# VectorE normalises the first two batches and adds late pairs of chunks; seven half tiles for eight

## What was changed

At the start VectorE normalises batches 0 and 1 and makes the low parts of their q and k, in place of GpSimd; GpSimd adds the bias of both in step -2. The loads of x are all issued by SyncE. The statistics of later batches are spread otherwise, six of them into steps 0 to 5, and the routing constants are made in step -1. ScalarE issues its first stack loads after the middle part of batch 1. The list of tiles has seven half tiles, and the last expert's lists are rounded otherwise, with two more small operations in the table. In the post stage the ring has seven places; GpSimd sums all 16 pairs, but adds only those of the first eight chunks; VectorE adds the other eight, behind post chunks 3 to 7. The last chunk is finished and stored in two halves.

```diff
-    X_GROUPS = [(-3, 0, 1), (-3, 1, 2), (-3, 2, 6), (-3, 6, 10), (-3, 10, 18), (2, 18, 20), (4, 20, 22),
-                (6, 22, 24), (8, 24, 26), (10, 26, 28), (12, 28, 30), (14, 30, B)]
+    X_GROUPS = [(-3, 0, 1), (-3, 1, 2), (-3, 2, 6), (-3, 6, 10), (-3, 10, 18), (6, 18, 20), (8, 20, 22),
+                (10, 22, 24), (12, 24, 26), (14, 26, 28), (16, 28, 30), (18, 30, B)]
     WIDEST = max(last - first for _, first, last in X_GROUPS)
 
-    RAMP_STATS = {(-3, 8): (0, 1)}
-    RAMP_STATS.update({(-2, h): (h - 1,) for h in range(3, 9)})
-    RAMP_STATS.update({(-2, h): (h - 2,) for h in range(10, 14)})
-    RAMP_STATS.update({(-1, h): (h + 2,) for h in range(10, H)})
+    RAMP_STATS = {(-3, 8): (0, 1), (-2, 3): (2, 3), (-2, 10): (4,), (-2, 12): (5, 6, 7),
+                  (-1, 10): (8,), (-1, 13): (9, 10, 11)}
+    RAMP_STATS.update({(t, 10): (t + 12,) for t in range(6)})
+
+    RAMP = 2
+    RAMP_LO = {(-2, 11): 0, (-1, 11): 1}
...
-    BIG, SMALL = TOP_K * T // TILE, E
+    BIG, SMALL = TOP_K * T // TILE, E - 1
...
-    R = 3
+    R = 7
...
+    LATE_BEHIND = {3: (0,), 4: (1, 2), 5: (3,), 6: (4, 5), 7: (6, 7)}
+
+    def whole(k):
+        return SUMS[k] < PRE
+
+    def late_before_own(n):
+        return next(r for r, taken in LATE_BEHIND.items() if n in taken) <= n + 1
...
-        return j % 5 == 4
+        return j % 5 == 3 and j > 3
 
     def entry_of(j):
-        return BIG + j // 5 if small(j) else j - j // 5
+        return BIG + j // 5 - 1 if small(j) else j - max(0, (j - 4) // 5)
...
-        parts_in = row_place[:, 0:R * TOP_K * Q * D].rearrange("p (n r b q d) -> p n r b q d", n=R, r=TOP_K, b=2, q=QB)
+
+
+        NEAR = 3
+        FAR = R - NEAR
+        PAIR = TOP_K * Q * D
+        near_parts = row_place[:, 0:NEAR * PAIR].rearrange("p (n r b q d) -> p n r b q d", n=NEAR, r=TOP_K, b=2, q=QB)
+        far_parts = place[:, 0:FAR * PAIR].rearrange("p (n r b q d) -> p n r b q d", n=FAR, r=TOP_K, b=2, q=QB)
+
+        def parts_in(k, r):
+            n = k % R
+            return near_parts[:, n, r, :, :, :] if n < NEAR else far_parts[:, n - NEAR, r, :, :, :]
...
+        ps_last = s_bank[0][:, :].rearrange("p (q d) -> p q d", d=D)
...
+            load_group(sp, 2)
             sp.dma_start(bo_sb[:, :], bo.rearrange("(a n) -> a n", a=1).broadcast_to([P, D])).then_inc(consts_loaded, 16)
             for w, src in ((wv_sb, wv), (wo_sb, wo), (router_sb, router_w)):
                 sp.dma_start(w[:, :], src).then_inc(consts_loaded, 16)
+            for n in range(3, 5):
+                load_group(sp, n)
...
+            for k in range(R):
+                load_parts(k)
+            for stored, loaded in ((0, 7), (None, 9), (2, None), (1, 8), (4, 11), (3, 10), (5, 12), (6, 13), (8, 15), (7, 14),
+                                   (10, None), (9, None), (12, None), (11, None), (14, None), (13, None)):
+                if stored is not None:
+                    store(stored)
+                if loaded is not None:
+                    load_parts(loaded)
+            for n in range(2):
+                store_half(n)
+            sp.wait_ge(out_stored, 16 * (CHUNKS + 1))
...
+                add_bias(b)
+
+            def add_bias(b):
+                if b < RAMP:
                     pool.wait_ge(consts_loaded, 16 * 4)
+                    pool.wait_ge(xn1_ready, b + 1)
                 pool.tensor_tensor(x1_all[:, b, :, :], x1_all[:, b, :, :],
                                    bo_sb[:, :].unsqueeze(1).broadcast_to([P, QB, D]), ALU.add).then_inc(xb_ready, 1)
...
+                if t == -2:
                     pool.memset(k_place[:, PLACES_AT_ONCE:], TWO_ONES).then_inc(rows_filled[1], 1)
+                    for b in range(RAMP):
+                        add_bias(b)
...
-                both = parts_in[:, k % R, 0, :, :, :]
-                pool.tensor_tensor(flat(both), flat(both), flat(parts_in[:, k % R, 1, :, :, :]),
+                pool.tensor_tensor(flat(parts_in(k, 0)), flat(parts_in(k, 0)), flat(parts_in(k, 1)),
                                    ALU.add).then_inc(pair_summed, 1)
-                wait(pool, pair_summed, k + 1)
-                c = SUMS[k]
-                wait(pool, y_kept, (c if c < PRE else TILES + c) + 1)
-                pool.tensor_tensor(flat(x1_chunk(c)), flat(x1_chunk(c)), flat(both), ALU.add).then_inc(sum_ready, 1)
+                if whole(k):
+                    c = SUMS[k]
+                    wait(pool, pair_summed, k + 1)
+                    wait(pool, y_kept, c + 1)
+                    pool.tensor_tensor(flat(x1_chunk(c)), flat(x1_chunk(c)), flat(parts_in(k, 0)),
+                                       ALU.add).then_inc(early_added, 1)
...
+                to = ps_y(b) if b < ALL - 1 or q < Q // 2 else ps_last
                 for f in range(FC):
-                    last = pe.matmul(ps_y(b)[:, q, :], hid[b % V][:, f, q * P:(q + 1) * P],
+                    last = pe.matmul(to[:, q, :], hid[b % V][:, f, q * P:(q + 1) * P],
                                      proj_sb[:, f, :] if j is None else proj[:, j % V, f, :],
                                      start=f == 0, stop=f == FC - 1, skip_group_check=True)
+                if b == ALL - 1 and q == Q // 2 - 1:
+                    last.then_inc(half_done, 1)
...
-            act.wait_ge(x_loaded[0], 16)
-            for n in range(2, 5):
-                load_group(act, n)
...
-                    if t == -1 and h == ACT_AT["qk_hi"] + 1:
+                    if t == -1 and h == ACT_AT["qk_mid"] + 1:
...
+            def norm_first(b):
+                dve.wait_ge(rstd1_ready, b + 1)
+                for q in range(QB):
+                    last = dve.tensor_scalar(xn1[:, b, q, :], x1_all[:, b, q, :], mv1[:, b, q, 0:1], rstd1[:, b, q:q + 1],
+                                             ALU.subtract, ALU.mult)
+                last.then_inc(xn1_ready, 1)
+
+            def low_first(b):
+                dve.wait_ge(qk_mid_ready, b + 1)
+                dve.tensor_tensor(qk_parts[:, b % 2, 2, :, :], qk_rest[:, :, :],
+                                  qk_parts[:, b % 2, 1, :, :], ALU.subtract).then_inc(qk_lo_ready, 1)
...
-                table_link(dve.tensor_reduce(sums[0][:, 0, PAD:], over[:, :, :].rearrange("p e (m a) -> p e m a", a=2)[:, :, :, 1],
-                                             AX.X, ALU.add))
+                halves = over[:, :, :].rearrange("p e (m a) -> p e m a", a=2)
+                table_link(dve.tensor_reduce(sums[0][:, 0, PAD:PAD + E - 1], halves[:, 0:E - 1, :, 1], AX.X, ALU.add))
+                table_link(dve.tensor_reduce(sums[0][:, 0, PAD + E - 1:], halves[:, E - 1:E, :, 0], AX.X, ALU.add))
...
+                table_link(dve.tensor_tensor(ends[:, 1, PAD + E - 1:], ends[:, 1, PAD + E - 1:],
+                                             ends[:, 1, PAD + E - 2:PAD + E - 1], ALU.max))
...
+            def add_late(n):
+                k = SUMS.index(PRE + n)
+                wait(dve, pair_summed, k + 1)
+                if not late_before_own(n):
+                    dve.wait_ge(y_kept, PRE + TILES + n + 1)
+                c = PRE + n
+                dve.tensor_tensor(flat(x1_chunk(c)), flat(x1_chunk(c)), flat(parts_in(k, 0)), ALU.add).then_inc(late_added, 1)
+
+            def finish_half(n):
+                c = CHUNKS - 1
+                dve.wait_ge(half_done if n == 0 else y_done, 1 if n == 0 else ALL)
+                rows_of = slice(n * QB, (n + 1) * QB)
+                dve.tensor_tensor(x1_chunk(c)[:, n, :, :], (ps_last if n else ps_y(ALL - 1))[:, rows_of, :],
+                                  x1_chunk(c)[:, n, :, :], ALU.add).then_inc(half_kept, 1)
...
-                if t == 0:
-                    route_constants()
...
+                    if (t, h) == (FIRST, 9):
+                        norm_first(0)
+                        dve.memset(k_place[:, 0:PLACES_AT_ONCE], TWO_ONES).then_inc(rows_filled[0], 1)
+                        norm_first(1)
+                    if (t, h) in RAMP_LO:
+                        low_first(RAMP_LO[t, h])
+                    if (t, h) == (-1, 12):
+                        route_constants()
...
+                for n in LATE_BEHIND.get(b - PRE - TILES, ()):
+                    add_late(n)
                 finish(b - 1)
                 mark_steps(routed(b), 2)
-            finish(ALL - 1)
+            dve.wait_ge(late_added, POST)
+            for n in range(2):
+                finish_half(n)
```

More of the change, by code:

```diff
@@ L93, in build, with kind_before @@
             SUMS.append(PRE + n)
+    LATE_BEHIND = {3: (0,), 4: (1, 2), 5: (3,), 6: (4, 5), 7: (6, 7)}
[3 more added lines that the diff above has]
+        return next(r for r, taken in LATE_BEHIND.items() if n in taken) <= n + 1
+    def kind_before(k):
+        return sum(whole(i) == whole(k) for i in range(k))
     def shared_use(t, name):
@@ L390, in build @@
         pair_summed = sem("pair_summed")
-        sum_ready = sem("sum_ready")
+        early_added = sem("early_added")
```

(48 more changed lines are left out.)

## The program it belongs to

```python
x = L0_attn_x                                 # 32 batches x 256 rows x 128, float32
x = x + attention(layernorm(x), wq, wk, wv, wo, bo)   # 16 heads of depth 8, softmax over 256
x = x + ffn(layernorm(x), router_w, w_fc, w_proj, shared_fc, shared_proj)

def ffn(x):                                   # 8192 rows
    probs = softmax(flat @ router_w.T)
    topk_p, topk_i = top_k(probs, 2)          # 2 of 8 experts for each row
    combine = topk_p / sum(topk_p), put at topk_i
    for e in range(8):                        # d_ff = 512
        out += square(relu(flat @ w_fc[e].T)) @ w_proj[e].T * combine[:, e:e+1]
    return out + square(relu(flat @ shared_fc.T)) @ shared_proj.T
```

## The kernel as it stood

| what | value |
|---|---|
| median of 3 runs | 868.3 us |
| the profiled execution, its own time | 869.97 us |
| its span in the trace | 867.9 us |
| granted TensorE clock, mean | 0.992 |
| busy in the span | PE 94%, DVE 82%, ACT 64%, POOL 57% |
| busy from 806 to 859 us (53 us) | PE 52.90, DVE 35.38, ACT 22.30, POOL 44.02 |
| share of the chain that ended last | PE 82%, DVE 10%, POOL 2% |
| VectorE's casts of routing constants (L1373 to L1378) | 25.25 to 27.64 us |
| TensorE's first scores (L791) | 24.26 us |
| GpSimd's first sum of a pair (L737) | 820.93 us |
| TensorE's last matmul ends | near 858.9 us |

### Its profile

One profiled execution on the slowest core, in us unless ns is written; L12 is line 12 of the kernel. 1 busy time (PEld: TensorE's weight loads), 2 busy tenths in 40 slices (PEclk: granted clock), 3 DMA queues, 4 the chain that ended last, 5 costly groups with the idle time before them and its releaser, 6 DMA issues.

```text
span 867.9 us, 22367 instructions
## 1 busy us (share of the span) xinstructions
PE 819.1 (94%) x7600; PEld 555.5 (64%) x7600; DVE 714.8 (82%) x1806; ACT 558.0 (64%) x1164; POOL 492.3 (57%) x608
## 2 busy tenths in 40 slices
PE   2688999999999999999999997999999999999995
PEld 1233454454545555555444566899999999999995
DVE  5878999999999999999998657777777778777672
ACT  1147888888888888898888643454545545454441
POOL 6222426245676667776657774235645655564698
PEclk9999999999999999999999999999999999999998
DMA  5675545646564655556451112436555555553387
GB/s 161 145 161 125 125 112 125 147 109 150 124 157 126 138 138 125 152 127 157 127 139 52 44 40 74 143 113 180 157 170 166 178 165 159 173 162 118 104 278 232
DMA packets 108287, 120.97 MB, mean 139 GB/s; under 512 B 13008, under 2 KB 82960, under 8 KB 108176
## 3 DMA queue, kind: packets, MB, share of 16 engines
q1 hardware_dynamic: 96304, 98.29, 44.0%
q0 software_dynamic: 8704, 18.37, 6.1%
q10 hardware_dynamic: 3168, 2.88, 1.1%
HBM read 69.60 MB, written 49.10 MB: 137 GB/s over the span
## 4 chain that ended last, share of the span: by engine, by line
PE 82%; DVE 10%; issue 3%; POOL 2%; DMA 1%; ACT 1%; SPq 0%; POOLq 0%; DVEq 0%
PE ps_o L825 14%; PE ps_s L791 14%; PE ps_s L960 11%; PE ps_turn L976 7%; PE ps_o L976 7%; PE ps_st L976 6%; DVE neg_max L1265 4%; PE ps_st L960 4%; PE ps_st L814 3%; PE ps_shared L778 3%; PE ps_turn L765 2%; PE ps_turn L769 2%; PE ps_shared L937 2%; PE ps_turn L837 2%; PE ps_shared L860 2%
## 5 line engine op out<-in xcount | busy, mean ns | idle before, releaser
L1265 DVE TENSOR_REDUCE neg_max<-ps_s 128x2 f32<-128x512 f32 x512 | 336.7, 678 | 24.6 <-PE ps_s L791 20.3
L1052 ACT ACTIVATE prob_place<-ps_st 128x512 f32<-128x512 f32 x512 | 293.3, 602 | 52.8 <-PE ps_st L814 47.9
L728 POOL DMA_INDIRECT pair_rows<-y_place,mark_row x144 | 138.3, 960 | 126.2 <-DVE mark_row L1498 65.3
L791 PE MATMUL ps_s<-k_place,place 48*128 48x256 bf16 x1024 | 183.3, 283 | 18.6 <-DVE neg_max L1265 10.8
L814 PE MATMUL ps_st<-place,k_place 51*128 51x256 bf16 x1024 | 180.5, 276 | 0.2
L1124 ACT ACTIVATE k_place<-prob_place 128x512 f32<-128x512 f32 (+1 forms) x148 | 84.4, 597 | 107.8 <-DVE prob_place L1474 106.1
L654 POOL DMA_INDIRECT slot_rows<-row_place,choice_row x128 | 126.4, 987 | 46.8 <-issue 35.2
L825 PE MATMUL ps_o<-prob_place,v_aug 128*32 128x256 f32 x2048 | 144.7, 390 | 0.0
L791 PEld LDWEIGHTS ps_s<-k_place,place 48*128 48x128 bf16 x1024 | 66.4, 95 | 122.3 <-issue 57.1
L1474 DVE TENSOR_SCALAR prob_place<-ps_s 128x512 f32<-128x512 f32 (+1 forms) x165 | 105.9, 650 | 9.9 <-ACT k_place L1124 2.0
L960 PE MATMUL ps_s<-xT_parts,fc_parts 128*128 128x512 f32 (+1 forms) x360 | 84.5, 379 | 0.0
(11 more groups left out here) (177 smaller groups left out, 1418.3 us busy)
## 6 DMA issues: line engine op xcount, KB each, us to landing
k_parts<-qk_place SPq DMA_DIRECT2D x93, 128.0 KB
place<-q_parts SPq DMA_DIRECT2D x62, 192.0 KB, 3.7
k_place<-k_parts SPq DMA_DIRECT2D x62, 192.0 KB, 4.3
place<-in_w_fc SPq DMA_DIRECT2D x40, 256.0 KB, 3.2
place<-in_w_proj SPq DMA_DIRECT2D x40, 256.0 KB, 3.0
place<-slot_rows SPq DMA_DIRECT2D x32, 272.0 KB, 2.9
row_place<-pair_rows SPq DMA_DIRECT2D x32, 256.0 KB, 3.3
q_parts<-qk_place SPq DMA_DIRECT2D x32, 192.0 KB
```

The costliest lines, as they stand in the source:

```text
L728: pool.indirect_dma_start(out=pair_rows, out_offset=bass.IndirectOffsetOnAxis(mark_row[:, j % V, q:q + 1], 0), in_=y[:, j % V, q, :], in_o ...
L791: done = pe.matmul(ps_s[S_BANK[h]][:, q, :], q_stack[part, b % U, h // 2, q * P:(q + 1) * P], k_stack[part, b % U, h // 2, :], start=True, ...
L1052: act.activation(probs[:, other(h) % 8, :, :], ps_st[h % 2][:, :, :], ACT.Exp, scale=SCALE).then_inc(exp_done, 1)
L1265: dve.tensor_reduce(neg_max[:, b % 2, :, h], ps_s[S_BANK[h]][:, :, :], AX.X, ALU.max, negate=True).then_inc(max_done, 1)
```

## Measured

Change in run time: -1.5%.

| | before | after |
|---|---|---|
| median | 868.96 us (868.24 to 870.29, 4 runs) | 856.52 us (854.50 to 856.67, 4 runs) |
| span of the profiled execution | 867.9 us | 852.4 us |
| TensorE's first post chunk begins | 806.20 us | 796.18 us |
| TensorE's last matmul ends | 858.90 us | 849.80 us |
| behind it until the span ends | 9.0 us | 2.6 us |

The ratio is 0.985 with a 95% interval of 0.9829 to 0.987: 12.4 us less by the medians, where 11.0 were forecast.

A forecast was written before the change was run, and what follows sets the result against it. TensorE was taken to bound the feed-forward part, a chain through several engines the start, GpSimd the very end. 3.2 + 3.4 - 0.4 + 5.3 - 0.5 = 11.0 us: 868.3 becomes 857.3 us, between 853.5 and 861.5.

The forecast's parts named there:

- End: Kernel's end: without eight adds GpSimd finishes some 5 us before TensorE; 9.0 us behind the last matmul become 3.7, gaining 5.3.
- what stands behind the last matmul: Very end: the last half chunk's add, about 0.4 us, and its store, together 3.7 us after TensorE's last matmul.
- Price on VectorE: Post stage: VectorE pays eight adds, has 17 us idle, but additions stretch beside GpSimd; 0.5 us allowed for TensorE's delay.
- The strongest way to a slower kernel: Post chunks bound by VectorE grow 1.7 us or more, 13.6 over eight, start's gain lost: about 873 us; slower 0.02.
- Half tile: Tile stage: one half tile costs TensorE 3.4 us, all on the path; extra table operations give back about 0.4 us.
- Start: Kernel's start: q and k parts about 4 us sooner; 4.0 us less 0.8 for six statistics in steps 0 to 5: 3.2.

## Review

### Why the prediction was right, and which of its terms were off

The main cause of the outcome is the end of the kernel, which gave 6.4 us. Before, GpSimd had 32 additions of about 1.3 us to do behind the routed tiles, and the span ended 9.0 us after TensorE's last matmul; with eight adds on VectorE, a ring of seven and the last chunk in halves it ends 2.6 us after it. This part alone took the time from 869.66 to 863.3 us, 6.4 of the change's 12.4 us. The start alone gave 4.5 us (865.21), the half tile alone 2.2 us (867.5). The three add up to 13.0 us, against 12.4 for all of them in one kernel. Each has an interval of about 3 us, so within that they are independent.

The larger ring and the eight adds were not run apart. The trace of the kernel before bounds what the ring could have given there without them. From the start of GpSimd's first sum to the end of its last add (view by windows: TensorE, weight loads, VectorE, ScalarE, GpSimd busy, granted clock, DMA share, GB/s):

```profile
820.93:864.60 43.67, 37.97 (x277) 35.25 (x275) 24.69 (x32) 14.57 (x26) 42.29 (x32) 0.96 0.84 266
```

GpSimd was busy for 42.29 of these 43.67 us, so with all 32 additions left to it about 1.4 us were to be had by earlier loads, an estimate from this row. The rest of the gain is the adds taken off it and, as the next list shows, the halves.

The forecast was 11.0 us less, 857.3 us; the time is 856.52. Its terms, one by one:

- End, forecast 5.3 us with 0.5 us given back by TensorE. GpSimd did leave the end, as forecast. The term that was mis-sized is what stands behind the last matmul: forecast 3.7 us, measured 2.6. The forecast took the store of before, 3.3 us, for the last half chunk; it took 2.15 us. With the halves undone 3.45 us stood behind the last matmul, 2.6 of them the store of the whole chunk behind its add. So about 0.7 us of the error was there for a whole chunk too, and why that store is shorter than before is open; halving is worth about 0.85 us in the trace. In the times it was 1.2 us (857.74 against 856.52), not clear of the spread.
- Price on VectorE, forecast 0.5 us for TensorE. The post stage on TensorE, from its first matmul to the last, grew from 52.7 to 53.6 us, 0.9 us; with the post stage changed alone it grew to 53.2, the 0.5 us of the forecast. VectorE's adds were forecast to stretch beside GpSimd, and most do: 1.76 us, and 0.68 where GpSimd is done. The view of the instructions on that line shows it (shortest, median and longest in ns):

```profile
L1574 DVE TENSOR_TENSOR x_all<-x_all,row_place x4: 678/1758/1772, 817.7 to 846.1; 128x512 f32<-128x512 f32 x4
...
L790 POOL TENSOR_TENSOR row_place<-row_place x8: 1272/1290/1733, 810.2 to 844.3; 128x512 f32<-128x512 f32 x8
```

  GpSimd's sums stretch too, from 1.27 to 1.73 us here and 1.74 in other places of the ring. The Trainium skill, SBUF — State Buffer, section "SBUF: two separate sides", says of an operation of VectorE with two SBUF inputs and one of GpSimd that reads SBUF that whichever starts first gets the pair of ports for the whole instruction and the other blocks. The trace agrees in kind: both stretch only while the other engine runs, and neither takes as much as both durations together (0.68 and 1.27 us). The strongest way to a slower kernel, each post chunk bound by VectorE and 1.7 us longer, did not come: VectorE's busy time in the 54 us of the post stage was 45.5 us, against 35.4 in 53 us before, and TensorE waited for others at two places only, 0.2 us until 832.67 us for VectorE's low part and 0.4 us until 845.96 us for ScalarE's square. That square was late because VectorE, at its adds until 841.87 us, was late with what it squares:

```profile
832.67 2.35 PE L1015 MATMUL ps_s<-xT_parts,sfc_parts 128*128 128x512 f32 x9 [0.18 <-DVE xT_parts L1509]
...
845.96 2.05 PE L1032 MATMUL ps_st<-proj_sb,k_place 128*128 128x128 f32 x16 [0.37 <-ACT k_place L1178]
```

  These are 0.6 of the 0.9 us; the rest is spread and not put down to anything. The stage in the view by windows:

```profile
796.00:850.00 54.00, 53.24 (x372) 48.77 (x371) 45.54 (x59) 22.14 (x39) 41.87 (x31) 1.00 0.72 241
```

- Half tile, forecast 3.4 us less 0.4 us for the table. The tile stage on TensorE, from the chunk ahead of it to the first chunk behind it, went from 252.41 to 249.65 us, 2.8 us less, of which 0.24 us is a new wait of the first tile for its rows. The extra table operations cost 0.4 us (the shift between the traces falls from 7.6 to 7.2 us over them). So 2.4 us from this part in the trace, against 3.0 forecast and 2.2 timed alone; 0.4 us of the forecast's 3.4 are not accounted for.
- Start, forecast 4.0 us less 0.8, measured 4.5 alone. The size is near, 1.3 us more than the 3.2 forecast, and the reason given for it was in part wrong, so that its nearness is in part luck. The first row maximum moved by 6.5 us between the two traces, but 0.7 us of that are chance: in three other traces, two with the start of before and one with the bias add alone moved, it comes at 26.93 to 27.09 us, and not at 27.77. How much of the rest lasts is best read from two kernels, the one with the end alone (start as before) and the changed one with its last chunk whole (start as changed). The record of the granted clock is 1.00 in both up to 90 us, and in both the two q matmuls take 1.22 us for batch 3 and 0.70 us for batch 4, so that the clock rises at the same place in both. ScalarE's copies of q and k of batches 6 and 24, in the timelines of the first and then of the second:

```profile
89.54 0.60 ACT L1081 ACTIVATE qk_place<-ps_turn 128x512 bf16<-128x512 f32 x1
```

```profile
339.95 0.60 ACT L1081 ACTIVATE qk_place<-ps_turn 128x512 bf16<-128x512 f32 x1
```

```profile
84.74 0.60 ACT L1090 ACTIVATE qk_place<-ps_turn 128x512 bf16<-128x512 f32 x1
```

```profile
335.73 0.60 ACT L1090 ACTIVATE qk_place<-ps_turn 128x512 bf16<-128x512 f32 x1
```

  The first maximum was 5.85 us earlier (21.24 against 27.09), batch 6 is 4.8 us earlier, and batch 24 is 4.2. So about 1.1 us are given back in the first steps, where the statistics were moved to, and another 0.6 in steps 17 and 18, where others now fall. That the statistics are the cause is read from where the losses stand; it was not tried. The forecast had 0.8 for the first and nothing for the second, and 4.0 for what is 5.85 ahead of both.

  The reason: the forecast said that the bias add held GpSimd's norm of batch 1, and that with VectorE's norms and a thinner row of statistics the low part comes earlier. With the bias add moved alone the norm of batch 1 was 6.4 us earlier and the first maximum still at 27.07 us, where a kernel with an unchanged start has it at 27.09. With norms and low parts back on GpSimd the first maximum came at 21.26 us, as with them on VectorE (21.24), and the kernel took 856.02 us, which the spread does not tell from 856.52. Its trace is 1.5 us behind from batch 6 to batch 24, against the one with the start alone: that much of the 4.2 us is VectorE's norms and low parts. What stood in the way of the first maximum was VectorE's own queue: six statistics and 2.4 us of casts ahead of the first maximum, and six more statistics ahead of the split of batch 0. Their new order, with the bias add moved, x loaded in another order and ScalarE's first stack loads behind the middle part, carries the rest, about 2.7 us. Whether it does so with the bias add left in its old place, and how it is shared among these edits, was not tried.

In the traces the three parts thus give 4.2, 2.4 and 5.5 us (9.0 less 2.6, less the 0.9 us of TensorE), 12.1 us in all, where the forecast had 3.2, 3.0 and 4.8.

The spans of the two traces differ by 15.5 us (867.9 and 852.4), more than the times, mostly because of the granted clock, which is not the same in them. In the view by windows, the kernel before from 68 to 72 us, where the changed one has 1.00:

```profile
68.00:72.00 4.00, 3.79 (x38) 1.45 (x38) 2.82 (x7) 2.68 (x5) 0.00 (x0) 0.67 0.71 198
```

And from 515 to 533 us, the kernel before, the changed one, and the changed one with its last chunk whole:

```profile
515.00:533.00 18.00, 13.10 (x78) 10.30 (x78) 13.24 (x43) 6.80 (x14) 5.26 (x6) 0.91 0.06 21
```

```profile
515.00:533.00 18.00, 12.89 (x98) 10.99 (x98) 14.96 (x51) 7.21 (x13) 6.58 (x7) 1.00 0.18 63
```

```profile
515.00:533.00 18.00, 13.32 (x95) 11.89 (x94) 13.45 (x46) 6.34 (x12) 7.69 (x8) 0.91 0.20 67
```

In the earlier stretch the step from the copy of q and k of batch 4 to that of batch 5 took 15.13 us before and 13.80 after: 1.3 us. In the traces of the other kernels it took 15.17 to 15.38 us where the clock falls in this step, and 13.67 and 13.79 us where it doesn't. In the later stretch the changed kernel with its last chunk whole had 0.91 too, with 5.47 us for the same matmuls, and so had all the traces of the other kernels, with 5.17 to 5.47 us. So the 1.00 is the luck of one execution and not the change. Taken from 15.5 us the two leave 12.6, and without the 0.7 us of chance in the first maximum 11.9; the medians say 12.4.

### What to carry to other kernels

Look at which engine still works behind the last matmul, and how long; work taken off that engine shortens the kernel only until the next one's end is reached (eight adds, 10.2 us of GpSimd's work, came off here, and this part gave 6.4), and a part that only shortens TensorE ahead of it counts less: with the start alone GpSimd's first sum came 5.3 us earlier and its last add 4.4. Before giving an engine's work to another because a chain runs through it, check what the last engine of the chain was doing when its data came: four score matmuls lay ready for 2.9 us here, and neither the freed norm nor the faster low parts showed in the first maximum, while the new order of the statistics, constants and loads did. An engine's share can show behind the point that one looks at: the norms and low parts gave nothing at the first maximum and 1.5 us from the fifth batch on. Compare medians, and read the granted clock by stretch before two traces are subtracted.

### What the runs showed of the hardware

- VectorE's add of two SBUF operands of 512 columns took 0.68 us alone and up to 1.78 us beside GpSimd; GpSimd's own took 1.27 us and up to 1.74. Eight such adds raised VectorE's busy time in the post stage by 10.2 us, and TensorE's post stage grew by 0.9 us (by 0.5 with the post stage changed alone).
- The record of the granted clock does not hold for the start of every trace. With the start alone it reads 0.50 from 21 to 55 us, in the changed kernel 1.00, yet the two q matmuls of a batch took 1.22 us in both at 39 us and 0.70 us later, and the copy of q and k of batch 3 came at 42.02 and 42.33 us. In all eight traces they took 1.22 us from 21 to 50 us, so all ran there as at 0.50, the lower of the two levels, whatever the record reads. The first line is from the trace with the start alone, the others from the changed kernel's:

```profile
39.08 1.22 PE L776 MATMUL ps_turn<-qk_place,wq_sb 128*128 128x256 f32 x2
```

```profile
39.38 1.22 PE L820 MATMUL ps_turn<-qk_place,wq_sb 128*128 128x256 f32 x2
...
70.78 0.70 PE L820 MATMUL ps_turn<-qk_place,wq_sb 128*128 128x256 f32 x2
```

- So the mean of that record says little of the time. Over the changed kernel's four runs it was 1.000, 0.996, 0.974 and 0.996, at 854.50, 856.66, 856.38 and 856.67 us. A stretch of 34 us recorded at 0.50 makes 0.02 of the mean, an estimate from the trace with the start alone (mean 0.971); whether the run with 0.974 differs by such a stretch is not shown. A stretch of 0.91 over 18 us in the feed-forward part did cost 1.6 us, and with it the matmuls of one chunk took 5.47 us for 3.84.
- From its issue behind VectorE's add to the end of the span the last store took 2.15 us for 128 KB and 2.6 us for 256 KB. The Trainium skill, DMA: Bandwidth & Descriptors, section "Anatomy of one DMA — SWDGE (gpsimd) path", gives about 2.0 us fixed and a term that grows with the bytes, for transfers that GpSimd issues; by that form the two would take about 2.3 and 2.6 us, an estimate. These were issued by SyncE, and the traces have 2.15 and 2.6; behind GpSimd's last add in the kernel before, 256 KB took 3.3 us.
